# The second pass over the rows reads stored f16 halves in place of normalising x again

## The edit

The first pass splits the normalised rows into f16 halves before the transposes: ScalarE writes the high half, VectorE the low half, both go to a new DRAM table (x16_table, 2 KB a row), TensorE transposes the eight 128x128 blocks of the halves in f16, and ScalarE copies all of them from PSUM in one instruction. The normalised rows have one buffer in place of two. The second pass loads the halves (eight buffers) and no longer normalises or splits x. The subtraction of the maximum moves from GpSimd to VectorE; the sums of k are built by an addition for each tile on VectorE, with two matmuls at the end, in place of four one-column matmuls for each tile. The maximum over partitions is taken with transposes, a reduction on VectorE and two matmuls in place of an all-reduce on GpSimd. The edge buffers (gathered rows, equality matrix, sums, messages, indices) are doubled, and the scatter keeps its wait for the scatter before it.

```diff
+def first_pass(nc, keep, f, x, dst, x16_table, h_table, y_table, dinv_table):
 
 
     with ExitStack() as st:
-        m = Mem(nc, st, keep.lasting)
+        m = Mem(nc, st, st)
         X, R = 4, 2
         xb = m.sb("a_x", [P, X, D])
-        xn = m.sb("a_xn", [P, R, D])
-        xT_hi = m.sb("a_xT_hi", [P, R, D], F16)
-        xT_lo = m.sb("a_xT_lo", [P, R, D], F16)
+        xn = m.sb("a_xn", [P, D])
+        x16 = m.sb("a_x16", [P, R, 2, D], F16)
+        xT = m.sb("a_xT", [P, R, 2, D], F16)
...
-        ps_x = m.ps("ap_x", [P, R, D])
+        ps_x = m.ps("ap_x", [P, R, 2, D], F16)
...
+                def store_halves(t):
+                    r, b = t.rows(), t.slot(R)
+                    sp.wait_ge(x_lo_ok, t.n + 1)
+                    sp.dma_start(x16_table[bass.ds(t.n * P, r), :], x16[0:r, b].rearrange("p a n -> p (a n)")
+                                 ).then_inc(x16_out[b], 16)
+
                 def load_targets(t):
                     if t.base % X == 0:
                         load_target_row(sp, t.uses(X), dst, dstrow, dstrow_in, t.base >= X, before_ok,
                                         t.j is None and t.base // X == ETILES - 1)
 
-                over_tiles(sp, X, [(3, load), (1, load_targets), (0, store)])
+                over_tiles(sp, X, [(3, load), (1, load_targets), (1, store_halves), (0, store)])
...
                 def norm(t):
+                    q = t.slot(X)
                     dve.wait_ge(rstd_ok, t.n + 1)
-                    dve.wait_ge(mean_ok, t.n + 1)
-                    if t.base >= R:
-                        dve.wait_ge(xT_ps, t.n + 1 - R)
-                    nc.vector.tensor_scalar(xn[:, t.slot(R), :], xb[:, t.slot(X), :],
-                                            keep.mean[:, bass.ds(t.n, 1)], keep.rstd[:, bass.ds(t.n, 1)],
+                    if t.base >= 1:
+                        dve.wait_ge(x_hi_ok, t.n)
+                        dve.wait_ge(x_lo_ok, t.n)
+                    nc.vector.tensor_scalar(xn[:], xb[:, q, :], mv[:, t.slot(R), 0:1], rs[:, q:q + 1],
                                             ALU.subtract, ALU.mult).then_inc(xn_ok, 1)
...
                 def low_half(t):
-                    dve.wait_ge(xT_hi_ok, t.n + 1)
+                    dve.wait_ge(x_hi_ok, t.n + 1)
                     b = t.slot(R)
-                    nc.vector.tensor_tensor(xT_lo[:, b, :], ps_x[:, b, :], xT_hi[:, b, :], ALU.subtract
-                                            ).then_inc(xT_lo_ok, 1)
+                    nc.vector.tensor_tensor(x16[:, b, 1, :], xn[:], x16[:, b, 0, :], ALU.subtract
+                                            ).then_inc(x_lo_ok, 1)
 
                 def bias_q(t):
                     b, q = t.slot(R), t.slot(X)
@@ -675,20 +688,28 @@
                 nc.vector.tensor_scalar(bias[:, QC:2 * QC], ps_q[:, 0, QC:2 * QC], keep.unscale[:, 0:1], None,
                                         ALU.mult).then_inc(bias_ok, 1)
                 dve.wait_ge(bias_ok, 2)
-                over_tiles(dve, X, [(1, norm), (-2, totals), (0, find_earlier), (-1, bias_q), (-2, reciprocals),
-                                    (-1, bias_k), (0, distance_to_spare), (-1, row_max), (2, statistics),
-                                    (0, distance_if_before), (-1, less_max), (-1, column_max),
+                over_tiles(dve, X, [(1, norm), (-2, totals), (0, find_earlier), (-1, bias_q), (1, low_half),
+                                    (-2, reciprocals), (-1, bias_k), (0, distance_to_spare), (-1, row_max),
+                                    (2, statistics), (0, distance_if_before), (-1, less_max), (-1, column_max),
                                     (0, target_or_spare), (2, aggregate), (0, self_loop), (0, keep_target),
-                                    (1, low_half), (-3, low_q)])
+                                    (-3, low_q)])
...
                 def high_half(t):
                     b = t.slot(R)
+                    act.wait_ge(xn_ok, t.n + 1)
+                    if t.base >= R:
+                        act.wait_ge(xT_ps, t.n + 1 - R)
+                        act.wait_ge(x16_out[b], 16 * t.uses(R))
+                    nc.scalar.activation(x16[:, b, 0, :], xn[:], ACT.Copy).then_inc(x_hi_ok, 1)
+
+                def transposed(t):
+                    b = t.slot(R)
                     act.wait_ge(xT_ps, t.n + 1)
                     if t.base >= R:
                         act.wait_ge(qk_ps, t.n + 1 - R)
-                    nc.scalar.activation(xT_hi[:, b, :], ps_x[:, b, :], ACT.Copy).then_inc(xT_hi_ok, 1)
+                    nc.scalar.activation(xT[:, b], ps_x[:, b], ACT.Copy).then_inc(xT_ok, 1)
...
-                over_tiles(act, X, [(0, h_rows), (-3, high_q), (1, high_half), (-1, exponent)])
+                over_tiles(act, X, [(1, high_half), (-3, high_q), (0, h_rows), (1, transposed), (-1, exponent)])
...
                 def transposes(t):
                     b = t.slot(R)
-                    pe.wait_ge(xn_ok, t.n + 1)
+                    pe.wait_ge(x_lo_ok, t.n + 1)
                     if t.base >= R:
-                        pe.wait_ge(xT_lo_ok, t.n + 1 - R)
-                    for k in range(KD):
-                        last = nc.tensor.transpose(ps_x[:, b, k * P:(k + 1) * P], xn[:, b, k * P:(k + 1) * P],
-                                                   keep.ident[:])
+                        pe.wait_ge(xT_ok, t.n + 1 - R)
+                    for half in range(2):
+                        for k in range(KD):
+                            cols = slice(k * P, (k + 1) * P)
+                            last = nc.tensor.transpose(ps_x[:, b, half, cols], x16[:, b, half, cols], f.ident16[:])
                     last.then_inc(xT_ps, 1)
...
+def second_pass(nc, keep, f, dst, x16_table, h_table, y_table, weights):
 
     with ExitStack() as st:
         m = Mem(nc, st, keep.lasting)
-        X, R = 4, 2
+        X, K, R = 8, 4, 2
...
                 def load(t):
                     if t.base >= X:
-                        sp.wait_ge(xn_ok, t.n + 1 - X)
-                    r = t.rows()
-                    sp.dma_start(xb[0:r, t.slot(X), :], x[bass.ds(t.n * P, r), :]).then_inc(x_in[t.slot(X)], 16)
+                        sp.wait_ge(g_ps, t.n + 1 - X)
+                    r, q = t.rows(), t.slot(X)
+                    sp.dma_start(xs[0:r, q].rearrange("p a n -> p (a n)"), x16_table[bass.ds(t.n * P, r), :]
+                                 ).then_inc(x_in[q], 16)
...
-                nc.gpsimd.partition_all_reduce(kmax_all[:], keep.kmax[:], P, ROP.max).then_inc(kmax_ready, 1)
...
                 def scatter(t):
                     if not has_edges(t):
                         return
-                    j = etile(t)
+                    j, e = etile(t), eslot(t)
+                    if t.base >= R * K:
+                        pool.wait_ge(added, 16 * (j - 1))
+                    stand_alone(pool)
+                    nc.gpsimd.tensor_copy(dst_at[:, e:e + 1], keep.target[:, bass.ds(j, 1)]).then_inc(dst_at_ok, 1)
+                    pool.wait_ge(dst_at_ok, j + 1)
                     pool.wait_ge(msg_ok, j + 1)
-                    if t.base >= X:
+                    if t.base >= K:
                         pool.wait_ge(added, 16 * j)
-                    nc.gpsimd.tensor_copy(index[:, 1:2], keep.target[:, bass.ds(j, 1)]).then_inc(target_ok, 1)
-                    pool.wait_ge(target_ok, j + 1)
                     stand_alone(pool)
-                    pool.indirect_dma_start(y_table, bass.IndirectOffsetOnAxis(index[:, 1:2], 0), msg[:], None,
-                                            compute_op=ALU.add).then_inc(added, 16)
-
-                pool.wait_ge(kmax_ready, 1)
-
-                def less_max(t):
-                    if t.base >= X:
-                        pool.wait_ge(k_lo_ok, t.n + 1 - X)
-                    r = t.rows()
-                    nc.gpsimd.tensor_tensor(kb[0:r, t.slot(X), :], keep.k[0:r, t.n, :], kmax_all[0:r], ALU.subtract
-                                            ).then_inc(less_ok, 1)
-
-                over_tiles(pool, X, [(2, gather), (3, less_max), (-4, scatter)])
+                    pool.indirect_dma_start(y_table, bass.IndirectOffsetOnAxis(dst_at[:, e:e + 1], 0), msg[:, e, :],
+                                            None, compute_op=ALU.add).then_inc(added, 16)
+
+                over_tiles(pool, X, [(3, gather), (-2, scatter)])
...
-                def norm(t):
-                    q, r = t.slot(X), t.rows()
-                    dve.wait_ge(x_in[q], 16 * (t.uses(X) + 1))
-                    if t.base >= X:
-                        dve.wait_ge(x_hi_ok, t.n + 1 - X)
-                        dve.wait_ge(x_lo_ok, t.n + 1 - X)
-                    nc.vector.tensor_scalar(xn[0:r, q, :], xb[0:r, q, :], keep.mean[0:r, bass.ds(t.n, 1)],
-                                            keep.rstd[0:r, bass.ds(t.n, 1)], ALU.subtract, ALU.mult
```

(141 more changed lines are left out.)

114 lines of the change are left out of this document (52 added, 62 removed).

## What the kernel has to compute

```python
xn = _layernorm(x)                                  # 10000 x 512
# graph convolution (edges plus one self loop for each row)
h = xn @ W
msg = h[src] * norm[:, None]
gnn = segment_sum(msg, dst, num_segments=N) + b
# slice attention, 8 heads of 64, 32 slices
x_mid = (xn @ W_in + b_in) ...                      # heads
q = softmax(x_mid @ Wq, axis=-1)
k = softmax(x_mid @ Wk, axis=-2)                    # over the 10000 rows
kv = einsum('bhns,bhnc->bhsc', k, x_mid @ Wv)
mix = (q @ kv) @ W_out + b_out
x = x + gnn + mix
x = x + ffn(layernorm(x))
```

## Baseline

| | |
|---|---|
| time, median of 3 runs | 1181.92 us (1180.94 to 1183.99) |
| profiled execution, its span | 1182.19 us, 1180.4 us |
| busy: TensorE, VectorE, ScalarE, GpSimd | 87%, 83%, 49%, 53% |
| first pass, 100 to 450 us: TensorE, VectorE busy | 350.00, 307.22 of 350 us |
| second pass, 600 to 650 us: TensorE, VectorE busy | 37.95, 50.00 of 50 us |
| second pass: issue to landing, scatter into y_table | 5.5 us |
| second pass: issue to landing, gather of h rows | 4.3 us |
| first pass: copy of 128x512 from PSUM to f16 on ScalarE | 598 ns |

### One profiled run, no edit

How to read it: one execution, slowest core, us unless ns; L and a number is a source line. 1 busy time by engine, 2 the same in 40 slices (tenths; PEclk the granted TensorE clock), 3 DMA queues, 4 the chain that set the end, 5 groups by cost and what they waited for, 6 DMA issues and landing times. The chain is left out here.

```text
span 1180.4 us, 23824 instructions
## 1 busy us (share of the span) xinstructions
PE 1029.1 (87%) x5891; PEld 582.8 (49%) x5891; DVE 980.6 (83%) x2443; ACT 580.8 (49%) x1289; POOL 627.8 (53%) x1142
## 2 busy tenths in 40 slices
PE   3299999999999999955777776599999999999983
PEld 3155555555555555522333334266666666666651
DVE  4588888888888888856999995557998988999987
ACT  2233333333333333324666662377777777777762
POOL 4133333333333333325777773167788888788883
PEclk9599999999999999977999998899999999999998
DMA  3143443343333333323677667222333333333212
GB/s 82 40 137 138 145 136 142 137 138 136 136 136 138 137 142 137 120 93 105 179 185 189 175 174 203 57 64 79 106 108 107 106 109 99 107 107 108 73 55 90
DMA packets 94190, 143.22 MB, mean 121 GB/s; under 512 B 22362, under 2 KB 27529, under 8 KB 94129
## 3 DMA queue, kind: packets, MB, share of 16 engines
q1 hardware_dynamic: 83440, 132.01, 33.9%
q0 software_dynamic: 5120, 10.50, 4.5%
q10 hardware_dynamic: 5568, 0.02, 0.3%
HBM read 75.41 MB, written 66.99 MB: 121 GB/s over the span
## 5 line engine op out<-in xcount | busy, mean ns | idle before, releaser
L710 ACT ACTIVATE a_h<-ap_h,hcoef 128x512 f32<-128x512 f32 x79 | 54.3, 687 | 316.4 <-PE ap_h L726 316.4
L512 POOL TENSOR_TENSOR a_q<-a_q,a_total 128x256 f32<-128x256 f32 x79 | 48.8, 618 | 167.7 <-DVE a_total L612 167.1
L726 PE MATMUL ap_h<-w_hi,a_xT_hi 128*128 128x512 f16 x316 | 120.8, 382 | 1.4 <-DVE a_xT_lo L565 1.4
L1459 PE MATMUL cp_z<-k_logits 128*128 128x264 f16 x948 | 120.8, 278 | 0.0
L726 PE MATMUL ap_h<-w_hi,a_xT_lo 128*128 128x512 f16 x316 | 120.7, 382 | 0.0
L726 PE MATMUL ap_h<-w_lo,a_xT_hi 128*128 128x512 f16 x316 | 120.5, 381 | 0.0
L747 PE MATMUL ap_qk<-w_hi,a_xT_lo 128*128 128x512 f16 x316 | 119.8, 379 | 0.0
L747 PE MATMUL ap_qk<-w_hi,a_xT_hi 128*128 128x512 f16 x316 | 119.8, 379 | 0.0
L747 PE MATMUL ap_qk<-w_lo,a_xT_hi 128*128 128x512 f16 x316 | 119.8, 379 | 0.0
L1490 PE MATMUL cp_o<-k_logits 128*128 128x512 f16 x474 | 115.2, 379 | 0.0
L1438 PE MATMUL cp_a<-k_logits,qT_hi 128*128 128x512 f16 x316 | 107.6, 384 | 7.7 <-PEq L1103 7.7
(11 more groups left out here) (267 smaller groups left out, 2795.3 us busy)
## 6 DMA issues: line engine op xcount, KB each, us to landing
a_x<-in_x SPq DMA_DIRECT2D x78, 256.0 KB, 2.6
h_table<-a_h SPq DMA_DIRECT2D x78, 256.0 KB, 2.0
y_table<-a_x SPq DMA_DIRECT2D x78, 256.0 KB, 2.0
b_x<-in_x SPq DMA_DIRECT2D x78, 256.0 KB, 2.8
c_y<-y_table SPq DMA_DIRECT2D x78, 256.0 KB, 2.7
out_x<-k_logits SPq DMA_DIRECT2D x78, 256.0 KB, 2.0
k_logits<-in_L_mix_W_in SPq DMA_DIRECT2D x2, 1024.0 KB, 6.1
g<-in_dst SPq DMA_DIRECT2D x19, 64.0 KB, 2.9
```

Source lines behind the costliest of these rows:

```text
L726: last = nc.tensor.matmul(ps_h[:, b, :], xs[:, b, k * P:(k + 1) * P], ws[:, k, D:2 * D], start=(k == 0 and n == 0), stop=(k == KD - 1 and ...
L1459: last = nc.tensor.matmul(ps_z[:, 0:ZC], xs[:, b, k * P:(k + 1) * P], ws[:, k, :], start=False, stop=(k == KD - 1 and n == 2))
```

## Expected

The prediction took VectorE to bound the second pass and TensorE the first. 1182 minus 39 (second-pass pace) minus 14 (its start) plus 1 (allowance) is 1130 us, range 1113 to 1152.

## Measured

| | before | after |
|---|---|---|
| time, median | 1182.16 us (1180.94 to 1183.99, 4 runs) | 1140.36 us (1135.99 to 1144.12, 4 runs) |
| profiled execution, its span | 1182.19, 1180.4 us | 1135.99, 1134.2 us |

The account below looks back on a forecast made before the run.

Parts of the forecast that it names:

- first step: Second pass: VectorE, busy 50 of 50 us, bounds it; relieving it brings 2.19 to 1.7 us a tile, saving 39 us.
- VectorE after the change: Second pass: two 512-wide VectorE operations a tile give way to two of 256 columns, leaving about 1.4 us a tile.
- The limits behind VectorE: Second pass: TensorE at most 1.79 us a tile, DMA engines 1.55, scatters 1.4, lying close together.
- The DMA engines: Second pass: busy for 0.71 of 2.19 us, so 1.55 us a tile for the same bytes.
- The scatters: Second pass: they follow each other at 5.5 us or more in four tiles, 1.4 us a tile.
- an allowance for waiting: Second pass: some waiting between the close limits was allowed for, giving 1.7 us a tile.
- The start of the pass: Start of the second pass: first product, 22.7 us after the pass began, comes forward by about 14 us.
- the late all-reduce: Start of the second pass: the all-reduce begins 7.29 us late; transposes, a reduction and two matmuls replace it.
- 1 us allowed: First pass: eight f16 transposes for four f32 about equal, added ScalarE work and stores should fit; 1 us in all.
- The strongest way to be slower: First pass: longer way to transposed halves leaves TensorE waiting about 1 us a tile; about 1208 us, slower 0.04.
- The terms: Whole kernel: minus 39 us second-pass pace, minus 14 us its start, plus 1 us allowed, from 1182 to 1130 us.

## Review

### Why the prediction was right, and where its reasons were not

**The main cause.** The kernel went from 1182.16 to 1140.36 us because a tile of the second pass takes 1.70 us in place of 2.19 (means over the pass; 1.71 and 2.23 in its middle), which is 38.6 of the 46.2 us between the two profiled executions. The forecast had 2.19 to 1.7 us and 39 us. Its first step, that VectorE bounds the pass (50 of 50 us busy) and is relieved, is shown by taking the halves back alone: with everything else of the change in place and x normalised and split again (with constants for mean and scale), VectorE was busy for 80 of 80 us, a tile took 2.11 us and the kernel 1161.4 us. Before the change all of TensorE's idle time in the middle of the pass (19.3 of 80 us) ended with VectorE's split of k.

**What the forecast missed in that step.** It put the whole gain in pace down to VectorE's relief, and GpSimd's list, which the change shortens too, was not among its limits. With only the subtraction of the maximum put back on GpSimd a tile took 1.90 us and the kernel 1146.1 us: there GpSimd is the limit. With the halves alone, and the rest of the second pass as before, VectorE fell to 22 of 80 us and the kernel still took 1175.6 us, 2.08 us a tile. GpSimd's list was close to full there, but what TensorE waited for was the row of edge targets, late in a list of loads; how far the halves alone would go without that wait is not shown. With only one edge buffer the pace was 2.26 us (1177.2 us), where ScalarE's next exponentials stand behind a message that waits for a scatter; with the stages of a tile moved further apart in the lists it was 1.82 us (1145.4 us).

**VectorE after the change.** The forecast put it at about 1.4 us a tile; it is busy for 52.53 us in 46.8 tiles, 1.12 us. It did not see that the two engines slow each other: the split of k, two inputs from SBUF, took 707 ns on average in the kernel before and 418 ns after; before, 18 of 36 splits fell beside a subtraction on GpSimd and took 1002 ns, the other 18 took 411 ns.

**The limits behind VectorE.** TensorE was bounded at 1.79 us at most, and 1.71 keeps to that; it is busy for 1.53 us. The DMA engines were put at 1.55 us; at 1.71 they are 0.92 busy, 1.57 us. The scatters were put at 1.4 us or more. In the trace they look like the bound (GpSimd waits for each landing), but with two independent chains the pace was still 1.69 us, so they are not. What stands between 1.53 and 1.71 us in the trace is a wait that the forecast did not have: six stops of TensorE, 8.5 of 80 us, each of which ends 1.4 us after VectorE got a row of edge targets that it had waited for; that is read from the trace, and no run removed this wait. That 1.7 us came out was an allowance for waiting, and its size was a lucky guess and not derived.

**The start of the pass.** Forecast 14 us, measured 11.9. The reason given, the late all-reduce, is half of it. Before the change GpSimd stood idle twice, 7.29 us in front of the all-reduce and 7.17 us in front of its first subtraction, and the first product came 22.7 us behind the first VectorE instruction of the pass. The change takes both off GpSimd, and either move is enough: with the all-reduce put back alone the first product stood at 10.9 us, with the subtraction put back alone at 9.0 us, against 10.8 us in the changed kernel; with both on GpSimd, where the halves alone were changed, at 22.9 us, with idle times of 7.60 and 6.94 us. What is left of the start is the first row of edge targets (5.41 us of waiting).

**The first pass.** Forecast even, with 1 us allowed: the pace is 5.84 against 5.83 us, and the second pass begins 2.7 us later, 2.1 us of it already at the first product of the first pass (55.3 against 53.2 us): a tile is now split before it is transposed, and the first transpose starts at 53.2 against 50.7 us. The strongest way to be slower, TensorE waiting 1 us in each tile for the longer way, did not occur: 350 of 350 us busy.

**The sum.** 1130 us was forecast and 1140.36 measured, inside 1113 to 1152. The terms add up to -52 us; the profiled execution shows -46.2 and the medians -41.8. The pace is as forecast (-38.6 against -39 us); the start gave 2.1 us less, the first pass cost 1.7 us more, and 1.8 us more on the way to the third pass had no term. The executions of the changed kernel are 8 us apart and the profiled one is the shortest; one trace cannot say where the others lost time.

### What to carry to other kernels

An engine that is 100% busy may be so in part because a neighbour slows it. The engine with the next longest list may end the gain early: before moving work off the bound, add up the lists of the others, with the waits in front of each DMA they issue. A change that relieves one limit has to be judged with the others in place: without the halves the rest of this change brought the pace from 2.23 to 2.11 us, without the move of the subtraction to 1.90, and the whole to 1.71. A wait in an engine's in-order list also holds what stands behind it, and a busy share does not show that: look at what the engine that should be busy waits for, and follow it back, here to one small load with a single buffer.

### What the runs showed of the hardware

VectorE operations with two inputs from SBUF took longer while GpSimd worked on SBUF: 1002 against 411 ns for the split of k (256 columns) beside a subtraction on GpSimd and beside none, both in the kernel before, and 970 against 419 ns for the addition when only a subtraction on GpSimd was put back. The Trainium skill, page "SBUF — State Buffer", section "Who interferes with whom", says that a VectorE instruction with two SBUF inputs contends with a GpSimd instruction that reads SBUF; the run with the subtraction put back agrees.

In the kernel before, GpSimd's all-reduce began 7.29 us after GpSimd was free, and the first elementwise operation on tiles after it another 7.17 us later. In front of each wait stand two MODIFY_POOL_CONFIG instructions, which the views in order of time leave out (their durations in ns, then their first and last start):

```profile
L831 POOLq MODIFY_POOL_CONFIG  x2: 11/14/16, 521.4 to 521.4; - x2
...
L865 POOLq MODIFY_POOL_CONFIG  x2: 98/98/98, 529.5 to 529.6; - x2
```

The wait behind the second pair, in order of time:

```profile
536.76 0.71 POOL L865 TENSOR_TENSOR b_k<-k_logits,b_kmax_all 128x256 f32<-128x256 f32 x1 [7.17 <-issue]
```

With the all-reduce put back and the subtraction on VectorE, a one-column copy behind the all-reduce began at once (530.34 us). With the subtraction put back and no all-reduce, no such instruction stands in front of the first subtraction, and it began at once (528.71 us). So on GpSimd it is the change between the two kinds of operation that costs about 7 us each way here. The Trainium skill, page "GPSIMD Engine Reference", section "2.1 Instruction dispatch", gives about 6 us for the first call to a freshly loaded kernel, measured from MODIFY_POOL_CONFIG. The waits here begin with that instruction and are some 1 us longer, which agrees in kind; what is loaded in them no run shows.
